# Reordering the first loads of a graph layer and the products behind them

## The chip, the core and the metric

The kernel runs on one core of a Trainium2 chip. The metric is the device time of one execution in microseconds (us). The engines are TensorE (PE, matrix products; its weight loads are listed as PEld), VectorE (DVE), ScalarE (ACT), GpSimd (POOL) and SyncE (SP, which only issues transfers here). Each engine runs its own list of instructions in order and waits on semaphores.

## The reference

A graph-attention and graph-convolution layer on 2048 nodes with 256 features, with a residual and a layer norm. In short:

```python
type_sum = adj @ x
attn_a = sigmoid(concat([type_sum, x]) @ Wa.T + ba)
attn_b = sigmoid(concat([type_sum, x]) @ Wb.T + bb)
h = x @ W_sa
scores = (h @ a_sa[0, :256])[:, None] + (h @ a_sa[0, 256:])[None, :]
e = where(adj != 0, exp(-leaky_relu(scores, 0.01)), 0)
x_a = (e / (e.sum(1, keepdims=True) + 1e-5)) @ h
x_b = adj @ (x @ W_gcnb) + b_gcnb
out = layernorm(x + sigmoid(attn_a * x_a + attn_b * x_b))
```

x is 2048 x 256, adj 2048 x 2048 of zeros and ones, W_sa and W_gcnb are 256 x 256.

## The kernel before

The nodes stand in 16 tiles of 128. For each tile the kernel makes a row of h (`project_e`: x times W_sa and the two score columns) and a row of y (`project_g`: x times W_gcnb and the four gate columns). Then, for each tile of output rows, it multiplies blocks of the transposed adjacency with y (`multiply_adj`) and blocks of the masked exponentials with h (`multiply_e`). That long part starts when all tiles are projected and takes most of the time.

Float32 products are done in split form: a number is rounded to a high part, and the rest is the low part. `xT_hi`, `xT_lo`, `w_hi` and `w_lo` are these parts of the transposed x and of the weights. A projection is three pairs of products (KC = 2 chunks of 128 features each): high x with high w, high x with low w (`multiply_lo`), low x with high w. For the first four tiles (HEAD = 4) the order of PE's work is written out by hand, in the functions printed below: `leading_g` is the first pair, `multiply_lo` the second and `rest_g` the third.

How x and the weights come in:

- SyncE issues x in eight pairs of tiles (`x_in[:, n]`, 256 KB each, semaphore `x_loaded[n]`); from pair 2 on it waits for pair n - 2 before it issues. The gate rows (Wa and Wb, 2 KB each) and a_sa, spread over all partitions (256 KB), are SyncE's too. ScalarE issues W_gcnb and W_sa, 256 KB each.
- PE turns a tile with `transpose_x` (two transposes into the bank `tr[t % 4]`). ScalarE rounds it into xT_hi (`split_x`, L509), VectorE makes xT_lo (L661).
- VectorE rounds W_gcnb (L692) and the gate columns (L694, after PE has turned the gate rows, L382); L696 makes the low gate columns. GpSimd makes the low part of W_gcnb (L283, semaphore `w_gcnb_lo`) and later that of W_sa (L288, `w_sa_lo`).
- VectorE forms the score columns from W_sa and a_sa (`multiply_a`, L702), rounds them (L715, `small_hi`) and makes their low part (L717, `score_w_lo`).

Before x arrives, PE runs products on zeros whose results nobody reads (`keep_busy`, L374): `WARM` counts them, ahead of tile 0's transposes, behind them, and behind tile 1's. After the four head tiles, `node_pair` projects two tiles at a time with `project_g` and `project_e`.

Of the kernel before, what the change touches and what calls it, by code (L numbers as in the profile page):

```python
# [5 lines left out]
P = 128  # L6
# [11 lines left out]
def gnn_layer(nc, x, adj, W_sa, a_sa, W_gcnb, b_gcnb, Wa, ba, Wb, bb, out):  # L18
    N, D = x.shape
    TILES = N // P  # L20
    KC = D // P
# [9 lines left out]
    PRO = 4  # L31
    FIRST = PRO
    HEAD = 4
    LAST = TILES - 1
    WARM = (14, 2, 1)
    PAIRS = TILES // 2


# [1 line left out]
    C_LR = D  # L40
# [16 lines left out]
    with ExitStack() as ctx:  # L57
# [51 lines left out]
        def bank_g(t):  # L109
            return acc_e[t] if t < 2 else acc_g[t % 2]  # L110

        def bank_e(t):
            return tr[2 + t] if t < 2 else acc_e[t % 2]
# [101 lines left out]
        @block.sync  # L215
        def _(sp):

            nc.sync.dma_start(x_in[:, 0], x_pairs[0]).then_inc(x_loaded[0], 16)
            nc.sync.dma_start(gate_rows[0:2 * KC, :],
                              Wa.rearrange("o (c p) -> (o c) p", p=P)).then_inc(gate_rows_in, 16)  # L220
            nc.sync.dma_start(gate_rows[2 * KC:4 * KC, :],
                              Wb.rearrange("o (c p) -> (o c) p", p=P)).then_inc(gate_rows_in, 16)
            nc.sync.dma_start(a_spread, a_sa.partition_broadcast(P)).then_inc(a_in, 16)
            for n in range(1, PAIRS):
                if n >= 2:
                    sp.wait_ge(x_loaded[n - 2], LOADED)
                nc.sync.dma_start(x_in[:, n], x_pairs[n]).then_inc(x_loaded[n], 16)
            nc.sync.dma_start(bias_row[:], b_gcnb.partition_broadcast(P)).then_inc(biases_in, 16)
            nc.sync.dma_start(gate_bias[:, 0:1], ba.partition_broadcast(P)).then_inc(biases_in, 16)
            nc.sync.dma_start(gate_bias[:, 1:2], bb.partition_broadcast(P)).then_inc(biases_in, 16)  # L230

            def turn_adj(t):
                sp.wait_ge(adj_loaded[t % ADJ_IN], LOADED * (t // ADJ_IN + 1))
                if t >= ADJ_TURNED:
                    for parity in range(2):
                        sp.wait_ge(adjT_ready[parity], QPT // 2 * (t - ADJ_TURNED + 1))
                nc.sync.dma_start_transpose(adj_turned[:, t % ADJ_TURNED],
                                            adj_in[:, t % ADJ_IN]).then_inc(turned[t % ADJ_TURNED], 16)

            def store_row(t):  # L240
                sp.wait_ge(out_ready, t + 1)
                nc.sync.dma_start(out_rows[t], row[:, t % ROWS]).then_inc(stored[t % ROWS], 16)

            for t in range(2 * ADJ_TURNED):
                turn_adj(t)
            for t in range(TILES):
                store_row(t)
                if t + 2 * ADJ_TURNED < TILES:
                    turn_adj(t + 2 * ADJ_TURNED)
            for s in range(ROWS):  # L250
                sp.wait_ge(stored[s], LOADED * (TILES // ROWS))

        @block.gpsimd
        def _(pool):
# [29 lines left out]
                                    w_hi[:, :, C_G:C_G + D].bitcast(F32), ALU.subtract).then_inc(w_gcnb_lo, 1)  # L284

            pool.wait_ge(w_sa_hi, 1)
            pool.wait_ge(score_w, 2 * KC)
            nc.gpsimd.tensor_tensor(w_lo[:, :, 0:D], w_raw[:, :, 0:D], w_hi[:, :, 0:D].bitcast(F32),  # L288
                                    ALU.subtract).then_inc(w_sa_lo, 1)

# [18 lines left out]
        def _(pe):  # L309

            def transpose_x(t):
                if t % 2 == 0:
                    pe.wait_ge(x_loaded[t // 2], LOADED)
                if t >= PRO:
                    pe.wait_ge(xT_lo_ready, t - PRO + 1)
                if HEAD + 2 <= t < HEAD + 4:
                    pe.wait_ge(h_lo_ready, t - HEAD - 1)
                if t == SPREAD_AT + 5:
                    pe.wait_ge(sl_spread, 1)
                for k in range(KC):  # L320
                    last = nc.tensor.transpose(tr[t % PRO][:, k * P:(k + 1) * P],  # L321
                                               x_in[:, t // 2, t % 2, k * P:(k + 1) * P], ident[:])
                last.then_inc(xT_tr, 1)
# [14 lines left out]

            def rest_g(t):
                pe.wait_ge(xT_lo_ready, t + 1)  # L340
                multiply_hi(bank_g(t), xT_lo, t, C_G, G_COLS, False).then_inc(proj_g_done, 1)

            def project_e(t):
                if t < 2:
                    pe.wait_ge(xT_lo_ready, t + 3)
                elif t < HEAD:
                    pe.wait_ge(y_lo_ready, t - 1)
                else:
                    pe.wait_ge(h_lo_ready, t - 1)
                if t == 0:  # L350
                    pe.wait_ge(w_sa_hi, 1)
                    pe.wait_ge(small_hi, 2)
                multiply_hi(bank_e(t), xT_hi, t, 0, E_COLS, True)
                if t == 0:
                    pe.wait_ge(w_sa_lo, 1)
                    pe.wait_ge(score_w_lo, 1)
                multiply_lo(bank_e(t), t, 0, E_COLS)
                multiply_hi(bank_e(t), xT_lo, t, 0, E_COLS, False).then_inc(proj_e_done, 1)

            def multiply_hi(ps, xt, t, col, cols, first):  # L360
                for k in range(KC):
                    last = nc.tensor.matmul(ps[:, 0:cols], xt[:, t % PRO, k * P:(k + 1) * P],  # L362
                                            w_hi[:, k, col:col + cols], start=(first and k == 0),
                                            stop=(not first and k == KC - 1))
                return last

            def multiply_lo(ps, t, col, cols):
                for k in range(KC):
                    nc.tensor.matmul(ps[:, 0:cols], xT_hi[:, t % PRO, k * P:(k + 1) * P], w_lo[:, k, col:col + cols],  # L369
                                     start=False, stop=False)  # L370

            def keep_busy(count):
                for _ in range(count):
                    nc.tensor.matmul(acc_g[1][:, 0:2 * P], e_hi[:, 0, 0:P], e_hi[:, 0, 0:2 * P], start=True, stop=True)  # L374
# [2 lines left out]
            keep_busy(WARM[0])  # L377
            pe.wait_ge(ident_ready, 1)
            transpose_x(0)
            keep_busy(WARM[1])  # L380
            pe.wait_ge(gate_rows_in, 2 * LOADED)
            nc.tensor.transpose(tr[3][:, 0:4 * KC], gate_rows[:], ident[0:4 * KC, 0:4 * KC]).then_inc(gate_cols_tr, 1)  # L382
            transpose_x(1)
            keep_busy(WARM[2])
            leading_g(0)
            leading_g(1)
            pe.wait_ge(gate_w_lo, 1)
            pe.wait_ge(w_gcnb_lo, 1)
            for t in range(2):
                multiply_lo(bank_g(t), t, C_G, G_COLS)  # L390
            transpose_x(2)
            transpose_x(3)
            for t in range(2):
                rest_g(t)
            for t in range(2, HEAD):
                leading_g(t)
                multiply_lo(bank_g(t), t, C_G, G_COLS)
            for t in range(2, HEAD):
                rest_g(t)
            transpose_x(4)  # L400
            transpose_x(5)
            for t in range(HEAD):
                project_e(t)

# [98 lines left out]
        def _(act):  # L503
# [25 lines left out]
            def node_tile(t):  # L529
# [10 lines left out]
                if t > SPREAD_AT:  # L540
                    first_exponential(t - SPREAD_AT - 1)

            nc.scalar.dma_start(w_raw[:, :, C_G:C_G + D],
                                W_gcnb.rearrange("(k p) d -> p k d", p=P)).then_inc(w_gcnb_in, 16)
            nc.scalar.dma_start(w_raw[:, :, 0:D], W_sa.rearrange("(k p) d -> p k d", p=P)).then_inc(w_sa_in, 16)
            split_x(0)
            split_x(1)
# [103 lines left out]
        def _(dve):  # L651
# [49 lines left out]
            def multiply_a(k, side):  # L701
                nc.vector.tensor_tensor_reduce(  # L702
                    out=e_full[:, k, side * D:(side + 1) * D], in0=w_raw[:, k, 0:D],
                    in1=a_spread[:, side * D:(side + 1) * D], scale=1.0, scalar=0.0, op0=ALU.mult, op1=ALU.add,
                    accum_out=w_raw[:, k, C_LR + side:C_LR + side + 1]).then_inc(score_w, 1)
# [3 lines left out]
            for k in range(KC):  # L709
                for side in range(2):  # L710
                    multiply_a(k, side)
            for t in range(2, HEAD):
                split_x(t)
            dve.wait_ge(score_w, 2 * KC)
            nc.vector.tensor_copy(w_hi[:, :, C_LR:C_LR + 2], w_raw[:, :, C_LR:C_LR + 2]).then_inc(small_hi, 1)  # L715
            dve.wait_ge(small_hi, 2)
            nc.vector.tensor_tensor(w_lo[:, :, C_LR:C_LR + 2], w_raw[:, :, C_LR:C_LR + 2],  # L717
                                    w_hi[:, :, C_LR:C_LR + 2].bitcast(F32), ALU.subtract).then_inc(score_w_lo, 1)
# [32 lines left out]
            def rest_e(n):  # L751
                if n >= E:
                    dve.wait_ge(mm_done, n - E + 1)

                dve.wait_ge(e_hi_ready, n + 1)
                nc.vector.tensor_tensor(e_lo[:, n % E], e_full[:, n % FULL], e_hi[:, n % E].bitcast(F32),  # L756
                                        ALU.subtract).then_inc(e_lo_ready, 1)
# [150 lines left out]
```

## Time and profile before

| | |
|---|---|
| time, median of 3 runs | 193.82 us (193.64 to 193.93) |
| profiled execution: time | 193.32 us |
| profiled execution: span | 191.5 us |
| PE busy | 184.6 us, 96% of the span |
| DVE, ACT, POOL busy | 160.4, 141.3, 53.3 us |

The span goes from the first instruction to the end of the last; the time has about 1.8 us around it. Times in the rows are microseconds from the span's start. PE's records overlap, since products are pipelined: the spacing of their starts is what one costs in a row of them, and the length of one record is more than that. The chain that ended last follows the work back from the last instruction, at each step to what released it.

### The profile page before, as it was taken

How to read it: one execution, taken by the hardware profiler on the slowest of the kernel's cores; microseconds unless marked ns; L12 is line 12 of the kernel's file. 1: busy time of each engine (PE TensorE's matmuls, PEld its weight loads, DVE VectorE, ACT ScalarE, POOL GpSimd, SP SyncE). 2: the span in 40 equal slices, each digit the busy share in tenths (PEclk: the TensorE clock that was granted, in tenths of full speed). 3: DMA queues.
4: the chain of work that ended last, by engine and by line, in shares of the span. 5: the costliest groups of instructions: out<-in, count | busy, mean ns of one | idle time of the engine just before them, and what ended most of it. 6: DMA issues, size and time to landing. Idle time of an engine off the chain costs nothing.

```text
span 191.5 us, 4363 instructions
## 1 busy us (share of the span) xinstructions
PE 184.6 (96%) x1527; PEld 183.7 (96%) x1527; DVE 160.4 (84%) x460; ACT 141.3 (74%) x337; POOL 53.3 (28%) x75
## 2 busy tenths in 40 slices
PE   7999999999999999999999999999999999999980
PEld 7899999999999999999999999999999999999970
DVE  0898899799999999888898888888888989897653
ACT  2578989999978988787878787788787878642320
POOL 1530011011260614333333333333313131323131
PEclk9999999999999999999999999999999999999997
DMA  6779899999999795959697968575905000000100
GB/s 177 238 153 240 180 207 158 63 183 145 216 193 205 159 181 108 178 91 142 108 123 128 118 134 154 97 153 98 153 27 113 27 0 27 5 27 0 33 27 27
DMA packets 41398, 22.97 MB, mean 120 GB/s; under 512 B 34312, under 2 KB 39072, under 8 KB 41376
## 3 DMA queue, kind: packets, MB, share of 16 engines
q1 hardware_dynamic: 38352, 12.99, 35.7%
q0 software_dynamic: 2480, 9.18, 29.5%
q10 hardware_dynamic: 544, 0.52, 0.8%
q8 instruction: 12, 0.20, 0.4%
q14 instruction: 10, 0.08, 0.1%
HBM read 20.58 MB, written 2.11 MB: 118 GB/s over the span
## 4 chain that ended last, share of the span: by engine, by line
PE 96%; DVE 1%; POOLq 0%; issue 0%; ACT 0%; POOL 0%
PE acc_e L463 16%; PE acc_g L439 16%; PE acc_e L456 16%; PE acc_e L458 15%; PE acc_g L442 15%; PE acc_e L362 4%; PE acc_g L362 4%; PE acc_e L369 2%; PE tr L321 2%; PE acc_g L374 2%; PE acc_g L369 2%; PE tr L471 1%; PE acc_g L437 1%; PE tr L362 1%; POOLq L57 0%; DVE row L875 0%
## 5 line engine op out<-in xcount | busy, mean ns | idle before, releaser
L439 PE MATMUL acc_g<-y,adjT 128*128 128x260 f32 x256 | 64.3, 283 | 0.0
L456 PE MATMUL acc_e<-h,e_hi 128*128 128x258 f32 x256 | 62.3, 281 | 0.0
L458 PE MATMUL acc_e<-h,e_hi 128*128 128x256 f32 x240 | 60.0, 282 | 0.0
L442 PE MATMUL acc_g<-y,adjT 128*128 128x256 f32 x240 | 59.5, 280 | 0.0
L587 ACT CAST e_hi<-e_full 128x512 fp32r<-128x512 f32 x64 | 39.7, 620 | 26.5 <-PE acc_e L463 25.1
L569 ACT ACTIVATE expo<-sl_row,score_n 128x256 f32<-128x256 f32 x112 | 50.5, 499 | 0.1
L756 DVE TENSOR_TENSOR e_lo<-e_full,e_hi 128x512 fp32r<-128x512 f32 x64 | 44.0, 688 | 7.3 <-ACT e_hi L587 7.0
L439 PEld LDWEIGHTS acc_g<-y,adjT 128*128 128x128 f32 x256 | 48.2, 188 | 0.0
L456 PEld LDWEIGHTS acc_e<-h,e_hi 128*128 128x128 f32 x256 | 47.7, 190 | 0.0
L442 PEld LDWEIGHTS acc_g<-y,adjT 128*128 128x128 f32 x240 | 45.4, 189 | 0.0
L458 PEld LDWEIGHTS acc_e<-h,e_hi 128*128 128x128 f32 x240 | 45.1, 188 | 0.0
L736 DVE SCALAR_TENSOR_TENSOR e_full<-adjT,expo 128x512 f32<-128x512 f32 x64 | 43.9, 687 | 0.4 <-issue 0.2
L463 PE MATMUL acc_e<-h,e_lo 128*128 128x258 f32 x256 | 41.1, 282 | 0.0
L463 PEld LDWEIGHTS acc_e<-h,e_lo 128*128 128x128 f32 x256 | 35.2, 189 | 0.0
L270 POOL TENSOR_TENSOR rstd<-moments,norm_consts 128x1 f32<-128x1 f32 x16 | 3.0, 187 | 90.4 <-DVE moments L819 90.4
L279 POOL TENSOR_SCALAR row<-row,moments,rstd 128x256 f32<-128x256 f32 x15 | 22.2, 1480 | 1.6
L580 ACT CAST adjT<-adj_turned 128x512 fp32r<-128x512 bf16 x32 | 19.4, 606 | 0.2 <-PE acc_g L442 0.2
L266 POOL DMA_DIRECT2D adj_in<-in_adj_dram x16 | 9.8, 612 | 30.3 <-DMA adj_turned<-adj_in 29.7
L273 POOL TENSOR_TENSOR rstd<-rstd,norm_consts 128x1 f32<-128x1 f32 x16 | 14.4, 901 | 1.3
L748 DVE CAST adjT<-adj_turned 128x512 fp32r<-128x512 bf16 x32 | 13.5, 421 | 0.0
L606 ACT ACTIVATE row<-row 128x256 f32<-128x256 f32 x16 | 6.5, 405 | 4.3 <-DVE row L875 2.9
L806 DVE SCALAR_TENSOR_TENSOR row<-acc_e,gates,row 128x256 f32<-128x256 f32 x16 | 7.7, 484 | 1.8
(96 smaller groups left out, 221.3 us busy)
## 6 DMA issues: line engine op xcount, KB each, us to landing
adj_in<-in_adj_dram POOLq DMA_DIRECT2D x16, 512.0 KB, 6.5
x_in<-in_x_dram SPq DMA_DIRECT2D x8, 256.0 KB, 4.1
out_dram<-row SPq DMA_DIRECT2D x16, 128.0 KB, 1.7
sl_row<-sl_dram POOLq DMA_DIRECT2D x1, 768.0 KB, 5.1
w_raw<-in_L_gnn_W_gcnb_dram ACTq DMA_DIRECT2D x1, 256.0 KB, 3.9
w_raw<-in_L_gnn_W_sa_dram ACTq DMA_DIRECT2D x1, 256.0 KB, 4.1
expo<-in_L_gnn_a_sa_dram SPq DMA_DIRECT2D x1, 256.0 KB, 4.3
adj_turned<-adj_in SPq DMA_TRANSPOSE x16, 5.7
```

What stands on the lines that cost most here:

```text
L279: nc.gpsimd.tensor_scalar(row[:, t % ROWS], row[:, t % ROWS], moments[:, t % ROWS, 0:1], rstd[:, t % 2], ALU.subtract, ALU.mult).then_inc( ...
L362: last = nc.tensor.matmul(ps[:, 0:cols], xt[:, t % PRO, k * P:(k + 1) * P], w_hi[:, k, col:col + cols], start=(first and k == 0), stop=(no ...
L439: last = nc.tensor.matmul(ps_g[:, 0:D + 4], blk, y[:, j, HI_PASS_G], start=(j == 0), stop=(j == TILES - 1))
L442: last = nc.tensor.matmul(ps_g[:, FEAT], blk, y[:, j, LO_PASS], start=False, stop=False, skip_group_check=True)
L456: nc.tensor.matmul(ps_e[:, 0:D + 2], blk, h[:, j, HI_PASS_E], start=(j == 0), stop=False)
L458: nc.tensor.matmul(ps_e[:, FEAT], blk, h[:, j, LO_PASS], start=False, stop=False, skip_group_check=True)
L463: last = nc.tensor.matmul(ps_e[:, 0:D + 2], e_lo[:, n % E, b * P:(b + 1) * P], h[:, j, HI_PASS_E], start=False, stop=(j == TILES - 1))
L569: last = nc.scalar.activation(expo[:, grp % 2, j], sl_row[:, GT * P * grp:GT * P * (grp + 1)], ACT.Exp, bias=score_n99[:, j, 1:2])
L580: nc.scalar.copy(adjT[:, n % ADJ_T].rearrange("p (b i) -> p b i", b=QB), adj_turned[:, tile % ADJ_TURNED, q * QB:(q + 1) * QB]).then_inc(a ...
L587: nc.scalar.copy(e_hi[:, n % E], e_full[:, n % FULL]).then_inc(e_hi_ready, 1)
L736: nc.vector.scalar_tensor_tensor(out=e_full[:, n % FULL].rearrange("p (b i) -> p b i", b=QB), in0=adjT[:, n % ADJ_T].bitcast(F32).rearrang ...
L756: nc.vector.tensor_tensor(e_lo[:, n % E], e_full[:, n % FULL], e_hi[:, n % E].bitcast(F32), ALU.subtract).then_inc(e_lo_ready, 1)
```

## The change

SyncE now issues x's first pair, W_gcnb, a_sa and x's second pair, then the others as before. ScalarE issues the two gate rows and then W_sa. PE runs 11, 1 and 1 warm-up products instead of 14, 2 and 1; the second count stands behind the gate rows' transpose instead of ahead of it. Tiles 2 and 3 are turned ahead of the low products of tiles 0 and 1 instead of behind them, and tiles 4 and 5 ahead of `rest_g` of tiles 2 and 3. In `project_e`, for every tile, the pair with the low part of the weights comes last. VectorE rounds the score columns ahead of its splits of tiles 2 and 3, and GpSimd's low part of W_sa waits for that rounding instead of for the score columns themselves.

```diff
-    WARM = (14, 2, 1)
+    WARM = (11, 1, 1)
...
             nc.sync.dma_start(x_in[:, 0], x_pairs[0]).then_inc(x_loaded[0], 16)
-            nc.sync.dma_start(gate_rows[0:2 * KC, :],
-                              Wa.rearrange("o (c p) -> (o c) p", p=P)).then_inc(gate_rows_in, 16)
-            nc.sync.dma_start(gate_rows[2 * KC:4 * KC, :],
-                              Wb.rearrange("o (c p) -> (o c) p", p=P)).then_inc(gate_rows_in, 16)
+            nc.sync.dma_start(w_raw[:, :, C_G:C_G + D], W_gcnb.rearrange("(k p) d -> p k d", p=P)).then_inc(w_gcnb_in, 16)
             nc.sync.dma_start(a_spread, a_sa.partition_broadcast(P)).then_inc(a_in, 16)
-            for n in range(1, PAIRS):
-                if n >= 2:
-                    sp.wait_ge(x_loaded[n - 2], LOADED)
+            nc.sync.dma_start(x_in[:, 1], x_pairs[1]).then_inc(x_loaded[1], 16)
+            for n in range(2, PAIRS):
+                sp.wait_ge(x_loaded[n - 2], LOADED)
                 nc.sync.dma_start(x_in[:, n], x_pairs[n]).then_inc(x_loaded[n], 16)
...
             pool.wait_ge(w_sa_hi, 1)
-            pool.wait_ge(score_w, 2 * KC)
+            pool.wait_ge(small_hi, 2)
...
             def rest_g(t):
                 pe.wait_ge(xT_lo_ready, t + 1)
-                multiply_hi(bank_g(t), xT_lo, t, C_G, G_COLS, False).then_inc(proj_g_done, 1)
+                multiply_hi(bank_g(t), xT_lo, t, C_G, G_COLS, False, True).then_inc(proj_g_done, 1)
...
                 multiply_hi(bank_e(t), xT_hi, t, 0, E_COLS, True)
+                multiply_hi(bank_e(t), xT_lo, t, 0, E_COLS, False)
+                rest_e(t)
+
+            def rest_e(t):
                 if t == 0:
                     pe.wait_ge(w_sa_lo, 1)
                     pe.wait_ge(score_w_lo, 1)
-                multiply_lo(bank_e(t), t, 0, E_COLS)
-                multiply_hi(bank_e(t), xT_lo, t, 0, E_COLS, False).then_inc(proj_e_done, 1)
+                multiply_lo(bank_e(t), t, 0, E_COLS, True).then_inc(proj_e_done, 1)
...
             transpose_x(0)
-            keep_busy(WARM[1])
             pe.wait_ge(gate_rows_in, 2 * LOADED)
             nc.tensor.transpose(tr[3][:, 0:4 * KC], gate_rows[:], ident[0:4 * KC, 0:4 * KC]).then_inc(gate_cols_tr, 1)
+            keep_busy(WARM[1])
             transpose_x(1)
             keep_busy(WARM[2])
             leading_g(0)
             leading_g(1)
             pe.wait_ge(gate_w_lo, 1)
+            transpose_x(2)
+            transpose_x(3)
             pe.wait_ge(w_gcnb_lo, 1)
             for t in range(2):
                 multiply_lo(bank_g(t), t, C_G, G_COLS)
-            transpose_x(2)
-            transpose_x(3)
             for t in range(2):
                 rest_g(t)
             for t in range(2, HEAD):
                 leading_g(t)
                 multiply_lo(bank_g(t), t, C_G, G_COLS)
+            transpose_x(4)
+            transpose_x(5)
             for t in range(2, HEAD):
                 rest_g(t)
-            transpose_x(4)
-            transpose_x(5)
+
             for t in range(HEAD):
                 project_e(t)
...
-            nc.scalar.dma_start(w_raw[:, :, C_G:C_G + D],
-                                W_gcnb.rearrange("(k p) d -> p k d", p=P)).then_inc(w_gcnb_in, 16)
+            nc.scalar.dma_start(gate_rows[0:2 * KC, :],
+                                Wa.rearrange("o (c p) -> (o c) p", p=P)).then_inc(gate_rows_in, 16)
+            nc.scalar.dma_start(gate_rows[2 * KC:4 * KC, :],
+                                Wb.rearrange("o (c p) -> (o c) p", p=P)).then_inc(gate_rows_in, 16)
             nc.scalar.dma_start(w_raw[:, :, 0:D], W_sa.rearrange("(k p) d -> p k d", p=P)).then_inc(w_sa_in, 16)
...
+            dve.wait_ge(score_w, 2 * KC)
+            nc.vector.tensor_copy(w_hi[:, :, C_LR:C_LR + 2], w_raw[:, :, C_LR:C_LR + 2]).then_inc(small_hi, 1)
             for t in range(2, HEAD):
                 split_x(t)
-            dve.wait_ge(score_w, 2 * KC)
-            nc.vector.tensor_copy(w_hi[:, :, C_LR:C_LR + 2], w_raw[:, :, C_LR:C_LR + 2]).then_inc(small_hi, 1)
```

`multiply_hi` and `multiply_lo` get an argument `end`, which marks the last product of a group; that alone changes in them.

## Rows read from the trace of the kernel before

**Rows 1.** The page: PE's part of the engines, and the chain by engine.

```profile
PE 184.6 (96%) x1527; PEld 183.7 (96%) x1527; DVE 160.4 (84%) x460; ACT 141.3 (74%) x337; POOL 53.3 (28%) x75
...
PE 96%; DVE 1%; POOLq 0%; issue 0%; ACT 0%; POOL 0%
```

**Rows 2.** Windows: stretch, its length, then busy us of PE, PEld, DVE, ACT, POOL.

```profile
6.66:20.00 13.34, 13.34 (x112) 13.27 (x112) 11.71 (x46) 9.63 (x32) 3.08 (x4) 1.00 0.87 196
...
120.00:183.70 63.70, 63.70 (x537) 63.70 (x536) 53.36 (x146) 42.77 (x95) 19.66 (x24) 1.00 0.30 57
```

**Rows 3.** Timeline of PE at the start: start us, us, what.

```profile
4.45 0.55 PE L321 MATMUL tr<-ident,x_in 128*128 128x128 f32 x2
...
6.66 0.72 PE L369 MATMUL acc_e<-w_lo,e_hi 128*128 128x260 f32 x4
7.22 0.60 PE L321 MATMUL tr<-ident,x_in 128*128 128x128 f32 x4
```

**Rows 4.** Timeline of ACT, DVE and POOL at the start.

```profile
1.78 1.28 ACT L509 ACT_TABLE_LOAD   x1 [1.78 <-issue]
...
4.65 0.43 DVE L692 CAST w_hi<-w_raw 128x512 fp32r<-128x512 f32 x1 [3.53 <-DMA w_raw<-in_L_gnn_W_gcnb_dram]
5.43 0.17 DVE L694 CAST w_hi<-tr 128x8 fp32r<-128x8 f32 x1 [0.35 <-PE tr L382]
...
8.05 0.76 DVE L661 TENSOR_TENSOR e_lo<-tr,e_hi 128x256 fp32r<-128x256 f32 x2
8.72 0.76 DVE L715 CAST w_hi<-w_raw 128x4 fp32r<-128x4 f32 x1
...
5.24 1.28 POOL L283 TENSOR_TENSOR w_lo<-w_raw,w_hi 128x512 fp32r<-128x512 f32 x1 [3.69 <-DVE w_hi L692]
8.16 1.29 POOL L288 TENSOR_TENSOR w_lo<-w_raw,w_hi 128x512 fp32r<-128x512 f32 x1 [1.64 <-DVE w_raw L702]
```

**Rows 5.** The chain in order of time, from 1 to 8 us: start us, us, what.

```profile
1.17 3.36 PE acc_g L374 x14
...
5.00 0.24 PE acc_g L374 x2
...
7.38 0.44 PE tr L321 x4
```

**Rows 6.** SyncE's issues of x's pairs 0, 1, 2, and each one's landing.

```profile
0.73 0.45 SPq L218 DMA_DIRECT2D x_in<-in_x_dram  x1
...
2.38 0.43 SPq L227 DMA_DIRECT2D x_in<-in_x_dram  x1
...
4.34 0.38 SPq L227 DMA_DIRECT2D x_in<-in_x_dram  x1
...
x_in<-in_x_dram SPq DMA_DIRECT2D x1, 256.0 KB, 3.6
...
x_in<-in_x_dram SPq DMA_DIRECT2D x1, 256.0 KB, 4.6
...
x_in<-in_x_dram SPq DMA_DIRECT2D x1, 256.0 KB, 3.3
```

**Rows 7.** Windows of the loading: the last three columns are clock, DMA share, GB/s.

```profile
1.75:7.00 5.25, 5.24 (x29) 4.55 (x28) 1.88 (x8) 2.55 (x4) 1.28 (x1) 1.00 0.95 296
...
1.75:2.50 0.75, 0.75 (x6) 0.75 (x5) 0.00 (x0) 0.72 (x1) 0.00 (x0) 1.00 0.70 116
2.50:3.25 0.75, 0.75 (x5) 0.75 (x5) 0.00 (x0) 0.56 (x1) 0.00 (x0) 1.00 0.95 306
3.25:4.00 0.75, 0.75 (x6) 0.75 (x5) 0.00 (x0) 0.00 (x0) 0.00 (x0) 1.00 1.09 381
4.00:4.75 0.75, 0.75 (x5) 0.56 (x5) 0.10 (x1) 0.00 (x0) 0.00 (x0) 1.00 1.03 313
...
7.25:7.50 0.25, 0.25 (x5) 0.25 (x4) 0.25 (x3) 0.00 (x0) 0.00 (x0) 1.00 0.01 4
```

**Rows 8.** Windows: PE idle after its last product, with the granted clock.

```profile
185.80:188.90 3.10, 0.01 (x1) 0.00 (x0) 1.55 (x5) 0.42 (x1) 0.75 (x2) 1.00 0.00 0
```

More of the change, by code:

```diff
@@ L356, in project_e, with multiply_hi @@
                     pe.wait_ge(score_w_lo, 1)
-                multiply_lo(bank_e(t), t, 0, E_COLS)
-                multiply_hi(bank_e(t), xT_lo, t, 0, E_COLS, False).then_inc(proj_e_done, 1)
-            def multiply_hi(ps, xt, t, col, cols, first):
+                multiply_lo(bank_e(t), t, 0, E_COLS, True).then_inc(proj_e_done, 1)
+            def multiply_hi(ps, xt, t, col, cols, first, end=False):
                 for k in range(KC):
@@ L363, in multiply_hi, with multiply_lo @@
                                             w_hi[:, k, col:col + cols], start=(first and k == 0),
-                                            stop=(not first and k == KC - 1))
+                                            stop=(end and k == KC - 1))
                 return last
-            def multiply_lo(ps, t, col, cols):
+            def multiply_lo(ps, t, col, cols, end=False):
                 for k in range(KC):
-                    nc.tensor.matmul(ps[:, 0:cols], xT_hi[:, t % PRO, k * P:(k + 1) * P], w_lo[:, k, col:col + cols],
-                                     start=False, stop=False)
+                    last = nc.tensor.matmul(ps[:, 0:cols], xT_hi[:, t % PRO, k * P:(k + 1) * P],
+                                            w_lo[:, k, col:col + cols], start=False, stop=(end and k == KC - 1))
+                return last
             def keep_busy(count):
```

## The prediction

> **What bounds the kernel now.** The page first: TensorE (PE) is busy for 96% of the span, and PE also makes 96% of the chain that ended last [rows 1]. So the first question is whether PE is busy with dense work or with stretched records. The windows view answers it: from 6.66 us on, PE is busy for every hundredth of every stretch, up to 183.70 [rows 2]. From 6.66 to the last adjacency product nothing that another engine or a transfer does reaches the end; the time is a start-up plus a fixed amount of PE work. One moment therefore matters: when does PE begin to run without a gap, and how much useful work has it done before that? I call it the dense point.
>
> The start-up is read from the timeline [rows 3]. PE runs warm-up products from 1.17, turns x tile 0 at 4.45, does a little useful work, and starts the first low product (L369, `multiply_lo` of tile 0) at 6.66; tiles 2 and 3 are turned at 7.22, and everything follows back to back. What PE waits for at 6.66 is w_gcnb_lo: GpSimd's subtraction L283 runs from 5.24 for 1.28 us and ends at 6.52, and it follows VectorE's L692, which waits for W_gcnb and starts at 4.65 [rows 4]. So L692's start to L369's start is 2.01 us, and the dense point of before hangs on W_gcnb.
>
> **What hangs on it after.** The change leaves all useful PE instructions as they are: six products for each projection, two transposes for each tile. Before the dense point of before, PE has turned tiles 0 and 1 and the gate rows and done the four products of leading_g(0) and leading_g(1). In the new order PE does the same and then comes to transpose_x(2), which waits for x's second pair, ahead of the low products. So the remaining work at that point is the same in both kernels, and the time changes by the difference between 6.66 and the moment that PE gets through this point. Two things must be there: x's second pair for the transposes, and w_gcnb_lo for the products behind them. Four transposes take 0.44 us [rows 5], so w_gcnb_lo has 0.44 us more than the transposes.
>
> **x's second pair.** In before it is issued at 2.38 and lands 4.6 us later, at 6.97 [rows 6]; PE comes to it at 7.22, so it cost nothing. It is the fifth of five loads of 256 KB (262 kB each; x's first pair, W_gcnb, W_sa, a_sa, itself), 1,315 kB with the gate rows. All five are still ahead of it or it itself in the new order, whichever queue they are on: W_gcnb goes from ScalarE's queue to SyncE's, the 4 kB of gate rows the other way, and the sum stays. The DMA share is 0.95 from 1.75 to 7.00 at 296 GB/s [rows 7], 1,554 kB: the five loads and a large part of x's third pair. So the DMA engines are what this landing waits for, and a reordering can only fill slow stretches. Early bound: the first 1.50 us as they are (0.75 at 116 and 0.75 at 306 GB/s, 317 kB by 3.25), the other 998 kB at the fastest stretch's 381 GB/s [rows 7]: 2.62 us, so 5.87. From the last bytes to the landing add about 0.35: x's third pair, issued at 4.34, lands 3.3 us later, at 7.6 [rows 6], and its traffic has all but ended by 7.25 [rows 7]. That gives 6.2. Late bound: x's first pair, now without W_gcnb beside it, moves at half the rate of 2.50 to 3.25 (153 instead of 306 GB/s), so 202 kB by 3.25, and the other 1,113 kB go at the slow stretch's 313 GB/s: 3.56 us, so 6.81, and 7.15 with the landing. Between 6.2 and 7.15 I go by the nearest row, the landing of before at 6.97 with the same bytes, less one thing that the change does remove: SyncE's queue had the small gate rows between its large loads, and in 4.00 to 4.75, as ScalarE's two loads run out, the rate falls from 381 to 313 GB/s [rows 7]. That is 51 kB, 0.16 us at 313 GB/s. So it lands at 6.81 (6.97 less 0.16). From landing to transpose takes 0.12 to 0.13 us (first pair: issued 0.73, landed 3.6 us later at 4.33 [rows 6], transpose at 4.45 [rows 3]). PE goes on at 6.94, against 6.66: +0.28 us.
>
> **W_gcnb.** It is now SyncE's second load and meets W_sa, which comes from ScalarE behind two small loads. Bounds in the same way: 524 kB gives 3.25 + 207/381 + 0.35 = 4.15; with all of W_sa ahead of it, 786 kB, 3.25 + 584/313 + 0.35 = 5.45. The nearest row is L692's 4.65 of before. With 2.01 us from L692 to the low product, and that product needed at 6.94 + 0.44 = 7.38, W_gcnb may come as late as 5.37 at no cost; only the last 0.1 us of its bounds would show.
>
> **The other edits, costed at nothing.** x's first pair lands sooner (262 kB with nothing large beside it), and four warm-up products go: 3 of 0.24 us and 1 of 0.12 [rows 5]. All of it lies ahead of the wait at 6.94, and after leading_g(1), by about 6.0, PE would stand idle for close to 1 us; that idle stretch is the cover, and without it these edits would be worth up to the 0.84 us of the products. Behind the waiting transpose stand the low products, ScalarE's `take_y` and VectorE's `take_y`; all shift with PE. The gate transpose right behind tile 0's takes its VectorE copy L694 off PE's way (5.43 now, 0.35 us behind L692's end [rows 4]); the same idle stretch covers it. ScalarE issues one load more, at most 0.45 us by SyncE's row for such an issue [rows 6], ahead of its table load; that load runs from 1.78 for 1.28 us [rows 4], and ScalarE's first rounding needs tile 0 turned, 4.45 in before, so there is about 1 us of cover.
>
> L715 moves ahead of the two splits and GpSimd's w_sa_lo waits for it. L715 takes 0.76 us while GpSimd's L288 runs and ends with it [rows 4]; ahead of L288 I take 0.17, its small neighbour L694's time. That brings the splits of tiles 2 and 3 0.17 us later, to about 9.0, and rest_g(2) comes on PE at 6.94 + 0.44 + 16 products of 0.12 + 0.44 = 9.7: 0.7 us of cover. L288 ends at about 9.5, and the low product of project_e(0), now last in its tile, comes at about 10.7. Without the cover each would cost its own lateness. For tiles 4 and up the new order inside project_e needs xT_lo two products sooner, but rest_g of the same tile, ahead of it on PE, has already waited for that. Turning tiles 4 and 5 sooner needs x's third pair by 9.3, and it lands at 7.6 now.
>
> **The sum.** The profiled execution took 193.32 us, 1.8 more than its span; 193.32 + 0.28 = 193.60. The runs' median is 193.82, 0.50 above the profiled one, so 194.10 for the median, with -0.33 (6.2) to +0.62 (7.15) from the landing alone: 193.5 to 194.45. A measurement of this kernel tells changes over 0.2% (0.39 us) from none, so +0.28 is no change.
>
> **Rivals.** (1) Faster: x's second pair lands by 6.14. For it: the first 0.75 us of traffic run at 116 GB/s, and if the first pair, with nothing beside it, ran at 306 from the start, 459 kB would be through by 3.25, the pair would land at 3.25 + 856/381 + 0.35 = 5.85, and PE would go on at 5.98, 0.68 us sooner. Against: the first pair had been issued 1 us ahead of that stretch, with four more loads close behind, and the rate was low all the same [rows 6, 7]; the change gives that start nothing. Middle price -0.5: 193.3.
>
> (2) Slower, and the opposite mechanism: the transposes' wait takes the place of w_gcnb_lo's and costs more, since the pair lands after 6.92, up to 7.15. For it: 6.97 is what it did with these bytes. Against: x's third pair already shares the last microsecond of before. Price +0.4 to +0.62: 194.35.
>
> (3) PE's clock. The same warm-up product takes 0.24 us at 1.17 and 0.12 at 5.00 [rows 5], though the profile prints a granted clock of 1.00 for both: 1.2 GHz first, 2.4 later, after PE ran without a break since 1.17. After the change PE stops at 3.81 (11 products of 0.24) for the first pair, and does small transposes in place of products. If the rise comes later, the dense work starts at the low level: its first eight products and four transposes (8 times 0.12 and 0.44, 1.40 us [rows 5]) would take twice as long. Price 0.28 and 0.70 to 1.40 more: 195.2. Against: at the end of the kernel PE is idle for 3.1 us at a clock of 1.00 [rows 8], so a gap of a few tenths does not lower it. The Trainium skill (TensorE: Matmul & The Clock Gate, Part 1, "What's actually happening") says that the slow level is the default and that activity releases it, and Part 4 that transposes do not count as busy in the same way: that speaks against trimming warm-up products. By that rule this rival's sum of 195.2 would hold; the trace agrees as far as the two spacings go, and no row shows what transposes do to it.
>
> **Chances.** The forecast (landing 6.3 to 6.9) 0.49, rival 1 0.19, rival 2 0.22, rival 3 0.10. So faster 0.19, no change 0.49, slower 0.32. The range 193.4 to 194.8 takes in the forecast, rival 2 and the nearer part of rival 1; it leaves out the deeper gains and the clock. The forecast's own range is 193.6 to 194.2.
>
> **What the profile after would show.** PE waiting before the transposes of tiles 2 and 3 for the load of x, from about 6.0 to 6.9, and no wait for w_gcnb_lo behind them; x's first pair turned well before 4.45; dense PE from there on; L715 near 0.17 us. Wrong would be: transposes of tiles 2 and 3 at 6.2 or sooner (rival 1), or products of 0.24 us behind them (rival 3).

## The result and the profile after

The changed kernel is slower: the ratio to the kernel before is 1.0097, with a 95% interval of 1.0081 to 1.0113. The median is 195.99 us over all seven executions and 195.77 over the six behind the ratio, of which five lie between 195.49 and 196.02 and one at 194.26; the kernel before took 193.64 in the same comparison. Some executions run some per cent longer, also of the kernel before: those over 1.5% above the fastest of their kernel (204.78 us here) are left out of the medians and ratios from here on, and the profiled executions of turns_behind and pair_third are among them. The difference of medians is 2.13 us (195.77 less 193.64). The forecast was 194.1 in a range of 193.4 to 194.8. The profiled execution took 196.02 us with a span of 194.2, 2.7 more than the span before.

The page of the kernel after: the span and the chain by engine.

```profile
span 194.2 us, 4355 instructions
...
PE 93%; DMA 3%; DVE 1%; SPq 1%; issue 0%; POOLq 0%; ACT 0%; POOL 0%
```

PE is still the bound, but a transfer now holds 3% of the chain, where PE alone held 96% before [rows 1]. The chain of waits in the first 14 us, in order of time (start, length, what), shows the transfer and what follows it:

```profile
2.24 5.81 DMA x_in<-in_x_dram
...
8.19 1.09 PE tr L318 x4
9.28 0.87 PE acc_e L369 x4
10.14 0.87 PE acc_e L362 x4
11.01 0.30 PE acc_g L362 x2
11.31 0.24 PE acc_g L369 x2
...
12.02 0.44 PE tr L318 x4
12.46 0.48 PE acc_g L362 x4
```

x's second pair lands at 8.05, and PE turns tiles 2 and 3 at 8.19. The same twenty instructions (four transposes, four low products, four of `rest_g`, eight products of tiles 2 and 3) stand in the chain of the kernel before, from the first low product to the first of `rest_g` of tile 2:

```profile
6.73 0.65 PE acc_e L369 x4
...
9.29 0.47 PE acc_g L362 x4
```

They start at 6.73 and end at 9.29 there, at 8.19 and 12.02 after. So the loss has two parts: they start 1.46 us later, and they take 3.83 instead of 2.56 us, 1.27 more. The sum is 2.73, and the spans differ by 2.7: nothing behind 12.02 adds to it.

The second part is seen in single rows. Four transposes take 1.09 us where four took 0.44 before [rows 5], and 0.66 behind a wait at the high clock (busy_8, below); four low products take 0.87, and from 11.31 on two products take 0.24 again, four 0.48. The view by windows (PE, PEld, DVE, ACT, POOL busy; then granted clock, DMA share, GB/s) names the clock:

```profile
4.20:7.55 3.35, 1.77 (x10) 1.25 (x9) 1.42 (x5) 0.74 (x2) 1.28 (x1) 1.00 0.78 261
7.60:10.95 3.35, 2.76 (x13) 2.79 (x14) 3.09 (x12) 1.70 (x4) 1.50 (x2) 0.50 0.44 152
11.05:14.45 3.40, 3.40 (x30) 3.40 (x30) 1.83 (x9) 1.74 (x6) 1.46 (x3) 1.00 0.78 170
```

The granted clock is 1.00 (2.4 GHz) from 4.20 to 7.55, 0.50 (1.2 GHz) from 7.60 to 10.95, and 1.00 again from 11.05. It fell while PE stood still, as PE's timeline shows (in square brackets the idle time ahead):

```profile
3.74 0.62 PE L318 MATMUL tr<-ident,x_in 128*128 128x128 f32 x2
...
5.01 1.01 PE L362 MATMUL acc_e<-w_hi,e_hi 128*128 128x260 f32 x4
8.19 1.09 PE L318 MATMUL tr<-ident,x_in 128*128 128x128 f32 x4 [2.17 <-DMA x_in<-in_x_dram]
```

`leading_g(1)` ends at 6.02, and PE is idle for 2.17 us; the clock falls 1.6 us into that stretch (7.60 less 6.02). The Trainium skill (TensorE: Matmul & The Clock Gate, Part 1, "What's actually happening") says that the slow level is the default and activity releases the fast one; these rows agree, with 1.00, then 0.50 from within the idle stretch on, then 1.00 behind 2.8 us of work.

The other parts of the change did what was forecast. VectorE's timeline:

```profile
4.34 0.43 DVE L696 CAST w_hi<-w_raw 128x512 fp32r<-128x512 f32 x1 [3.22 <-DMA w_raw<-in_L_gnn_W_gcnb_dram]
...
9.13 0.17 DVE L717 CAST w_hi<-w_raw 128x4 fp32r<-128x4 f32 x1
```

W_gcnb is rounded at 4.34 (4.65 before [rows 4]), and the rounding of the score columns, now ahead of GpSimd's subtraction, takes 0.17 us instead of 0.76 [rows 4].

### The profile page after: what moved, and what is told of

The parts are those of the page before. It is cut to its first block, busy times and chain, and to the rows that moved or that the text cites. A ratio compares the mean times of both kernels' runs of the same rounds, so it can differ in the third digit from the quotient of the medians.

```text
span 194.2 us, 4355 instructions
## 1 busy us (share of the span) xinstructions
PE 185.1 (95%) x1523; PEld 184.0 (95%) x1523; DVE 160.6 (83%) x460; ACT 141.9 (73%) x337; POOL 53.3 (27%) x75
## 4 chain that ended last, share of the span: by engine, by line
PE 93%; DMA 3%; DVE 1%; SPq 1%; issue 0%; POOLq 0%; ACT 0%; POOL 0%
PE acc_e L465 16%; PE acc_g L441 16%; PE acc_e L458 16%; PE acc_e L460 15%; PE acc_g L444 15%; PE acc_e L362 4%; PE acc_g L362 3%; DMA x_in<-in_x_dram 3%; PE acc_e L369 2%; PE tr L318 2%; PE acc_g L369 2%; PE tr L473 1%; PE acc_g L439 1%; PE tr L362 0%; POOLq L57 0%
```

## The experiments

Theory: PE's wait for x's second pair is what hurts, since PE is idle in it, and the idle stretch also brings the clock down; the pair is late because of what now stands ahead of it on SyncE's queue. Rivals: the new loads cost by themselves, whatever PE's order (first rival); the shorter warm-up costs the clock by itself (second rival). Times are medians, worked out from the list of each run's times; each ratio is to the kernel before on the same chip, with its 95% interval. Diffs are against the kernel after unless said. The additional warm-up products are read by nobody; all else computes the same layer.

| kernel | median us | ratio to before |
|---|---|---|
| after | 195.77 | 1.0097 (1.0081 to 1.0113) |
| loads_alone | 194.00 | 1.0011 (1.0000 to 1.0021) |
| loads_back | 195.69 | 1.0095 (1.0076 to 1.0114) |
| turns_behind | 193.72 | 1.0002 (0.9992 to 1.0012) |
| busy_wait | 194.94 | 1.0090 (1.0057 to 1.0123) |
| busy_8 | 194.22 | 1.0025 (1.0017 to 1.0034) |
| warm_14 | 194.12 | 1.0033 (1.0014 to 1.0052) |
| loads_back_warm_14 | 193.76 | 1.0016 (0.9997 to 1.0036) |
| pair_third | 193.59 | 0.9988 (0.9961 to 1.0015) |
| pair_third_14 | 193.63 | 1.0001 (0.9990 to 1.0011) |
| both | 193.50 | 1.0002 (0.9991 to 1.0013) |
| both_14 | 193.59 | 0.9996 (0.9976 to 1.0017) |
| both_pool | 194.24 | 1.0021 (0.9998 to 1.0044) |

The kernel before had medians of 193.58 to 193.72 beside these. A few single executions far from the rest (one of 195.8 in warm_14, two over 195.1 in loads_back_warm_14, one of 197.5 in busy_wait) weigh in the ratios and hardly in the medians.

**The new loads alone** (the order of the issues in short, against the kernel before; its PE order and warm-up stay):

```diff
 SyncE:  x_in[:, 0]
-        gate_rows (Wa), gate_rows (Wb)
+        W_gcnb
         a_sa
         x_in[:, 1]
 ScalarE:
-        W_gcnb
+        gate_rows (Wa), gate_rows (Wb)
         W_sa
```

> The loads of the changed kernel alone, with the product order and the 14, 2, 1 warm-up products of before. Theory (the new loads bring x's second pair at about 8.06 instead of 6.97, and PE waits for it): the low products of tiles 0 and 1 run first, then PE waits for the pair until about 8.2 and has 0.5 us more done than in the changed kernel: slower than before by 0.8 to 1.1 us, 194.4 to 194.7. Rival (the order of the products on PE is the cost, the loads are harmless): within 0.4 us of before.

It measured 194.00 us, +0.11%. Its pair lands late as well (its chain has the load from 2.24 for 5.64 us) and tiles 2 and 3 are turned at 7.92 instead of 7.38, but the low products stand ahead of that wait, and the clock stays up. It came out below the 194.4 to 194.7 of my theory, as the rival said: the loads by themselves are not the 0.97%.

**The loads of before in the kernel after**: the edit above, the other way round.

> The changed kernel with the loads of before. Theory: x's second pair lands at 6.97 again, PE turns tile 2 at 7.1 and is slower than before by 0.44 us at most, with no drop of the clock behind it: 193.7 to 194.1. Rival (the order on PE costs by itself): still slower by 1 us or more, 194.6 and up. A second rival (11 warm-up products end at 3.7 and x's first pair lands at 4.33, so the clock rises later): products at 0.24 us behind 4.8, and 194.6 and up as well, but with that mark in the trace.

It measured 195.69 us, as slow as after, though x's second pair landed sooner (7.3 instead of 8.05). Its chain:

```profile
4.46 0.66 PE tr L321 x2
...
6.57 1.05 PE acc_e L365 x4
7.61 0.93 PE tr L321 x4
8.54 0.87 PE acc_e L372 x4
...
11.53 0.24 PE acc_g L372 x2
```

PE goes straight from the leading products to the transposes, with no wait. But four products take 0.87 and four transposes 0.93, and two products take 0.24 only from 11.53 on: here the clock did not fall, it had not risen yet. The theory, 193.7 to 194.1, was wrong; this spoke for the second rival. PE's only wait between the warm-up and 11 us is this one, ahead of tile 0's transposes (total, times, longest):

```profile
PE tr L321 <- DMA x_in<-in_x_dram: 0.6, 1, 0.6
```

**Tiles 2 and 3 turned behind the low products**, with all else as after:

```diff
             pe.wait_ge(gate_w_lo, 1)
-            transpose_x(2)
-            transpose_x(3)
             pe.wait_ge(w_gcnb_lo, 1)
             for t in range(2):
                 multiply_lo(bank_g(t), t, C_G, G_COLS)
+            transpose_x(2)
+            transpose_x(3)
```

> The changed kernel with the transposes of tiles 2 and 3 behind the low products of tiles 0 and 1, as before; loads unchanged from the changed kernel. Theory: the low products fill 0.5 us of the wait, and PE is idle for 1.4 us instead of 2.3; without a drop of the clock 194.2 to 194.7, with the drop 195.4. Rival (the position of the transposes is harmless): 196.0 as the changed kernel.

It measured 193.72 us, +0.02%: this one move gives back the whole loss, 2.05 us by the medians, and more than I expected even without a drop of the clock (194.2 to 194.7). All the other edits of the change, the eleven warm-up products too, are still in this kernel, so together they cost nothing that shows as long as the transposes stand behind the low products.

**Sixteen, then eight, unread products in the wait**:

```diff
             pe.wait_ge(gate_w_lo, 1)
+            keep_busy(16)
             transpose_x(2)
```

> The changed kernel with 16 warm-up products (1.9 us) put ahead of the transposes of tiles 2 and 3, inside the wait. Theory (about half of the loss is the clock, which falls because PE stands idle): no stretch at 0.24 us a product behind the wait, and faster than the changed kernel by 1.2 to 1.4 us, 194.6 to 194.8. Rival (the low stretch costs nothing, or the clock falls for another reason): 196.0 or more.

> The changed kernel with 8 warm-up products (1.0 us) in the wait ahead of the transposes of tiles 2 and 3, where 16 lasted until 0.7 us after the pair had landed. Theory (what is left with the clock held is the wait itself): the transposes start when the pair lands, 7.6 to 8.1, no stretch at 0.24 us, 194.2 to 194.7. Rival (8 are too few to hold the clock): about 196.

Sixteen measured 194.94, a little above the range; by its ratio, with two of its eight executions at 196.01 and 197.52, it can't be told from after. They take 1.91 us and end at 8.44, while the pair had landed at about 7.5 in that execution, so they are themselves late. Eight end before the pair lands, and measured 194.22, 1.55 us faster than after. The chain of busy_8:

```profile
2.24 5.67 DMA x_in<-in_x_dram
...
7.96 0.66 PE tr L318 x4
8.62 0.48 PE acc_e L369 x4
```

The pair is nearly as late as in after (7.91 against 8.05), yet the four low products take 0.48 instead of 0.87. From 7.96 the twenty instructions take 2.57 us, as in before (2.56), where after needs 3.83. The products do nothing but keep PE busy in the wait. This separates the two parts: the clock's share of the loss is gone, the wait's stays. In this execution the clock had not yet risen ahead of them: the four leading products take 1.25 us (1.01 in after), the eight behind them 1.24:

```profile
5.63 1.25 PE L362 MATMUL acc_e<-w_hi,e_hi 128*128 128x260 f32 x4
6.67 1.24 PE L375 MATMUL acc_g<-e_hi 128*128 128x256 f32 x8
```

**Fourteen warm-up products in place of eleven**, first in after, then in loads_back (there 14, 2 and 1, as before, so four more):

```diff
-    WARM = (11, 1, 1)
+    WARM = (14, 1, 1)
```

> The changed kernel with 14 warm-up products instead of 11 ahead of tile 0. Theory (the clock falls because PE is idle for some 2 us ahead of the transposes of tiles 2 and 3): the same idle stretch is still there, the time stays at 195.5 to 196.2. Rival (the three missing products are what costs the clock): 194.3 to 194.8.

> The changed kernel with the loads and the warm-up counts of before: the order of the work alone is changed. Theory (with x's second pair at about 7.0 to 7.3 the order costs only the low products that could have run in the wait, 0.4 to 0.8 us; the clock of the run with 11 products rose late because PE stood idle from 3.7 to 4.46 and again ahead of the pair): 193.9 to 194.5, all products behind the wait at 0.12 us. Rival (the position of the transposes alone is enough to cost the clock): 195 and up, products at 0.24 us behind the wait.

warm_14 measured 194.12, 1.65 us faster than after; the rival won (194.3 to 194.8, and the time is a little below that), since I had put the clock's fall down to the wait alone. Its chain and PE's wait:

```profile
2.24 5.37 DMA x_in<-in_x_dram
...
7.74 0.63 PE tr L318 x4
8.37 0.48 PE acc_e L369 x4
```

```profile
PE tr L318 <- DMA x_in<-in_x_dram: 0.7, 1, 0.7
```

The three products delay PE's first transposes to 4.33 (3.74 in after), the leading products end later, and the wait shrinks to 0.7 us; behind it the products run at the high level. loads_back_warm_14 measured 193.76, 1.93 us faster than loads_back, and its transposes and products run at the high level from 7.58 on:

```profile
7.58 0.44 PE tr L321 x4
8.02 0.48 PE acc_e L372 x4
```

So with the transposes ahead of the low products, in either load order, the three or four products that were costed at nothing are worth 1.6 to 1.9 us.

**x's second pair ahead of a_sa on SyncE's queue**, with 11 warm-up products, then with 14:

```diff
-            nc.sync.dma_start(a_spread, a_sa.partition_broadcast(P)).then_inc(a_in, 16)
             nc.sync.dma_start(x_in[:, 1], x_pairs[1]).then_inc(x_loaded[1], 16)
+            nc.sync.dma_start(a_spread, a_sa.partition_broadcast(P)).then_inc(a_in, 16)
```

> The changed kernel with x's second pair ahead of a_sa on SyncE's queue. Theory (a_sa's 256 KB ahead of the pair delay it): the pair lands 0.8 us or more sooner, by 7.0, the idle stretch of PE shrinks to about 1 us; a_sa then lands later and with it VectorE's score columns and the splits of tiles 2 and 3 queued behind them, so PE may wait again for xT_lo at tile 2's low product; in all 193.9 to 195. Rival (the landing doesn't depend on what stands ahead of it in the queue): the pair still lands at 7.5 or later, 195.5 to 196.2.

> The changed kernel with x's second pair ahead of a_sa and 14 warm-up products; the transposes of tiles 2 and 3 stay ahead of the low products, where they can fill the wait for w_gcnb_lo if the pair is there by about 6. Theory (with 11 products the order of the changed kernel loses when the pair or the clock is late; 14 hold the clock): median 193.3 to 193.6, no execution above 194.5 apart from disturbed ones. Rival (a late share of the pair is what spreads the times): the times spread from 193.2 to 195 as with 11.

They measured 193.59 and 193.63, no different from before; the first is below the range of its theory, so with this load order eleven products cost nothing in the median. Of the twelve executions behind pair_third's median six lie between 193.17 and 193.40 and one at 195.0, so its interval is wide. With 14 products the pair lands at 6.6 and the tiles are turned at 7.31, without a wait. The profiled execution of pair_third, at 197.13 us, is another matter: the pair lands at 7.63, and products take 0.21 us each until 13.86. In this order, too, neither the landing nor the clock is certain with eleven products.

**That and the turns behind the low products together** (the two diffs above), the same with 14 products, and the first with GpSimd's wait for the score columns taken off (its low part of W_sa then waits for W_sa's rounding alone, and is otherwise the same):

```diff
             pool.wait_ge(w_sa_hi, 1)
-            pool.wait_ge(small_hi, 2)
```

> The changed kernel with two edits: the transposes of tiles 2 and 3 behind the low products again, and x's second pair ahead of a_sa. Theory (what costs is PE's wait for the pair and the clock that goes with it; W_gcnb lands 0.3 us sooner in the new loads, at 4.3): the low products start at 6.3 to 6.45, the pair is there when they end, PE runs without a gap from there, 193.2 to 193.5, faster than before by 0.2 to 0.5 us; VectorE's splits of tiles 2 and 3, behind the score columns that wait for a later a_sa, can take 0.3 us of it back at tile 2's last products. Rival (a share of the pair lands late in this order too): PE waits up to 7.6 and the time is that of before, 193.6 to 193.9.

> The same with 14 warm-up products. Theory (with nothing idle behind them the count decides little): within 0.3 us of the run with 11. Rival (three more products hold the clock in executions in which 11 don't): a smaller spread of the times and a lower median.

> The two edits, and GpSimd's low part of W_sa waits for the rounded W_sa alone, not for VectorE's score columns. Theory (that wait lies off PE's way as long as the low products of the h projections stand last): within 0.2 us of the run with the two edits. Rival (GpSimd's late start is what PE waits for at the first h projection, since a_sa lands later there): faster than it by 0.3 us or more.

The first measured 193.50, at the upper end of its range and not told apart from before (193.58); the second, 193.59, not from the first. The chain of both shows a start-up with both edits in which PE hardly waits:

```profile
1.25 3.14 DMA w_raw<-in_L_gnn_W_gcnb_dram
4.41 0.44 DVE w_hi L696
...
4.99 1.29 POOL w_lo L280
...
6.42 0.72 PE acc_e L369 x4
7.14 0.44 PE tr L318 x4
```

It hangs on W_gcnb again, as before did, and its low products come 0.31 us sooner (6.42 against 6.73); the span is 0.3 us shorter. That execution, at 193.02, is the fastest of its kernel, and the medians tie.

both_pool measured 194.24, 0.74 us over both, against the theory (within 0.2) and its rival (faster). Its timeline has GpSimd's subtraction for W_sa, and VectorE's first product for the score columns beside it:

```profile
6.92 1.29 POOL L284 TENSOR_TENSOR w_lo<-w_raw,w_hi 128x512 fp32r<-128x512 f32 x1 [0.77 <-ACT w_hi L552]
```

```profile
7.24 1.25 DVE L705 CUSTOM_DVE_ANT_0 e_full<-w_raw,expo 128x256 f32<-128x256 f32 x1 [0.87 <-DMA expo<-in_L_gnn_a_sa_dram]
...
9.65 0.75 DVE L664 TENSOR_TENSOR e_lo<-tr,e_hi 128x256 fp32r<-128x256 f32 x2
```

and the same instruction in both, where GpSimd's subtraction comes at 8.64:

```profile
6.82 0.42 DVE L706 CUSTOM_DVE_ANT_0 e_full<-w_raw,expo 128x256 f32<-128x256 f32 x1 [0.77 <-DMA expo<-in_L_gnn_a_sa_dram]
```

It takes 1.25 instead of 0.42 us, the splits of tiles 2 and 3 behind it start at 9.65 instead of 8.40, and PE waits for them until 10.12. Of the 1.25 us by which the splits start later, 0.83 are this and 0.42 the later start of that first product. So in these profiles the wait that holds GpSimd back until the score columns are done earns its place.

No version beats the kernel before by more than the measurement can tell.

## Why the prediction was wrong, step by step

**What hangs on what: right.** The dense point moved from w_gcnb_lo to x's second pair; PE waits ahead of the transposes of tiles 2 and 3, and no wait for w_gcnb_lo stands behind them. x's first pair was turned at 3.74, well before 4.45; W_gcnb was there at 4.34, inside its bounds; L715 (L717 after) took 0.17.

**"The other edits, costed at nothing": the step that failed.** The reasoning was that three warm-up products lie ahead of an idle stretch, which covers them. The cover is real in time, and PE's idle stretch was even longer than expected. But the products' use is not their time: they keep PE busy while it waits for data, and the clock follows that. Put back, they take 1.65 us off after (warm_14) and 1.93 us off loads_back (loads_back_warm_14); eight products put into the wait itself take 1.55 us off (busy_8). "Cover" was therefore the wrong test: in after's profile the clock falls inside the very idle time that was to hide the edit, and in loads_back, which has no such idle time, it rises late. The count alone is not the cause either: with the transposes behind the low products (turns_behind 193.72; both 193.50 against both_14 193.59) or the pair ahead of a_sa (pair_third 193.59 against pair_third_14 193.63) eleven products cost nothing in the medians. What costs is the smaller count together with the transposes ahead of the low products, in the two load orders with a_sa ahead of the pair.

**The rejection of rival 3 failed with it.** Its mechanism is the one that happened, and its price, 0.28 plus 0.70 to 1.40, was near: the clock's part measured 1.27 in the profiled execution. It got a chance of 0.10 because of [rows 8], 3.1 us of idle PE at a clock of 1.00. The next row of the same idle stretch in before, left out there, says that the clock did fall in it:

```profile
189.10:191.40 2.30, 0.00 (x0) 0.00 (x0) 0.18 (x1) 0.00 (x0) 0.00 (x0) 0.50 0.17 57
```

Those 3.1 us stand behind some 180 us without a gap; the idle stretch of after, in which the clock fell within 1.6 us, stands behind 1.8 us at the high level (4.20 to 6.02). A row from one stretch was used for another with a different history. The rival also named a late rise, and loads_back shows that one; the profiled execution of after shows a fall. One reading was a little off: the warm-up products start 0.21 us apart, not 0.24, so eleven end in time for the transposes at 3.74, not 3.81.

**The landing of x's second pair: right place, wrong bounds.** Forecast 6.81, bounds 6.2 to 7.15; measured 8.05 in after, and 7.5 to 7.9 in loads_alone, busy_wait, busy_8 and warm_14, which have the same loads. The late bound took 313 GB/s as the slowest rate, from [rows 7]. Before moved 313, 322 and 320 GB/s from 4.00 to 6.25, after 265, 205 and 294. The later two rows of before, then the three of after:

```profile
4.75:5.50 0.75, 0.75 (x7) 0.59 (x6) 0.40 (x2) 0.37 (x1) 0.26 (x1) 1.00 0.96 322
5.50:6.25 0.75, 0.74 (x6) 0.51 (x5) 0.64 (x4) 0.45 (x2) 0.75 (x1) 1.00 0.96 320
```

```profile
4.00:4.75 0.75, 0.75 (x5) 0.45 (x4) 0.41 (x2) 0.36 (x1) 0.00 (x0) 1.00 0.76 265
4.75:5.50 0.75, 0.71 (x6) 0.51 (x4) 0.60 (x5) 0.38 (x2) 0.57 (x1) 1.00 0.73 205
5.50:6.25 0.75, 0.51 (x2) 0.30 (x2) 0.41 (x1) 0.00 (x0) 0.71 (x1) 1.00 0.85 294
```

After's DMA share of 0.73 to 0.85 says that the DMA engines were not full there. The forecast summed bytes over both queues ("the sum stays") and so left out the order on one queue. The view of the queues gives packets, MB and share of 16 engines; q1 carries SyncE's loads, q10 ScalarE's. From 1 to 4 us, first before, then after:

```profile
q1 hardware_dynamic: 280, 0.26, 36.1%
q10 hardware_dynamic: 341, 0.34, 32.6%
```

```profile
q1 hardware_dynamic: 544, 0.52, 62.8%
q10 hardware_dynamic: 95, 0.09, 11.7%
```

From 4 to 6.25 us, q1 alone, first after, then both, in which the pair stands ahead of a_sa:

```profile
q1 hardware_dynamic: 287, 0.40, 56.1%
```

```profile
q1 hardware_dynamic: 508, 0.62, 83.1%
```

W_gcnb moved into the queue that the pair is in, so 0.26 MB more stand ahead of it there; and with a_sa ahead of the pair that queue moves 0.40 MB in 2.25 us, against 0.62 with the pair ahead. warm_14 and pair_third_14 differ in this exchange alone, and the pair lands at 7.6 in one and at 6.6 in the other. With the pair first it lands at 5.8 to 6.6 in the profiled executions of both, both_14, both_pool and pair_third_14, so rival 1's landing by 6.14 came in two of them (both, both_14), by one more exchange; but in that of pair_third it lands at 7.63, so the order on the queue is not all. The price of the late landing in the profile is the 1.46 us by which the dense work began later. At the medians the whole loss is smaller than in the profile, 2.13 for 2.73, since the profiled execution of before lay 0.32 below its median and that of after 0.25 above. By the medians busy_8 and warm_14, whose products behind the wait run at the high level, are still 0.50 and 0.40 us over their kernel before (193.72). So of the 2.13 us some 1.3 (the profiled stretch) to 1.6 us (busy_8) are the clock, and the rest is the wait.

**Rival 2** (the same wait, +0.4 to +0.62) is what remains without the clock, 0.50 and 0.40 us in busy_8 and warm_14, though the pair landed later than its 7.15. **Rival 1** did not come in this order of loads.

**Open.** Why does the 0.31 us that W_gcnb's early landing gives in both's profile not show in its median? Executions differ in when the clock rises, and one profile does not show the rest of them. Nor is it shown why turns_behind, with its loads in the same order as busy_8, has none of the 0.50 us that busy_8 keeps. Also open is why W_sa, issued by ScalarE at about 1.6, lands 6.0 us later in after, and after 3.5 in both; the order is not the reason, since it takes 3.4 in warm_14, which has after's loads, and 5.8 in pair_third, which has both's. That a_sa's packets hold back the DMA engines is argued from the rates, not shown. Two runs are missing that would part the count from the order: the kernel before with eleven warm-up products, and loads_back with the transposes behind the low products.

## What to carry to other kernels

That an idle stretch hides the time of a warm-up product does not make it free to remove the product: ask whether PE is still busy enough to keep the fast clock until its dense work begins, and fill a wait that cannot be avoided with useful work (turns_behind) or unread work that ends before the data come (busy_8). When a load changes queues, sum the bytes that stand ahead of each load on its own queue, not over all queues, and look for a slow one ahead of it. Read an idle stretch to its end before arguing from it, and be wary of using it for a stretch with other work ahead of it.

## What the runs showed of the hardware

In after the clock fell 1.6 us into an idle stretch of 2.17 us, and in loads_back PE was busy from 4.46 on with only small gaps and still ran at the low level until about 11, while with four more warm-up products the level was high by 7.58. The kernels both and both_pool, with eleven warm-up products too, ran their low products at the high level from 6.4 and 6.5 on. There PE had no wait ahead of tile 0, as against 0.57 us in loads_back; but pair_third had none either and ran at the low level until 13.86, so that this decides it is not shown.

Single executions of one kernel fall into separate places: after at 195.99 to 196.02 (three), 195.49 and 195.55, and 194.26; loads_back at 195.66 to 195.77, and once at 194.66. Only one execution of each is profiled, but the mean granted clock of every execution is on record. It is 0.985 to 0.987 in the three of after near 196.0, the profiled one among them, and 0.994 in the other three. The low stretch from 7.60 to 10.95 alone takes 0.009 off the mean, so the three near 196.0 fit such a fall, and the two at 195.5 cannot have had one. Those two may have had a late rise as in loads_back (0.995 to 0.996), which this mean does not show; that is not proved. With fourteen products it is not excluded either: the one execution of warm_14 at 195.80 has 0.986, against 0.994 to 0.998 in the others behind its median.
